# A graph-attention and quantised-FFN kernel: the FFN stage rebuilt, its bf16 rows transposed by DMA

## The chip, the cores and the metric

The kernel runs on one core of one Trainium2 chip. The metric is the device time of one execution in microseconds (us). The kernel before takes 2268.39 us, the median of 3 runs (2267.18 to 2269.72).

## The reference

`x` has 10000 rows (nodes) of 768 float32 values; 5000 edges are given as `src` and `dst`. Two steps follow each other, each with a residual:

```python
x = x + _L0_gnn_ref(_layernorm(x), Wsrc, bsrc, Wdst, bdst, attn, ln_w, ln_b, on_w, on_b, src, dst)
x = x + _L0_ffn_ref(_layernorm(x)[None], w1, b1, alpha_w1, alpha_a1, w2, b2, alpha_w2, alpha_a2)[0]
```

The first is a two-layer graph attention, each layer closed by a layer norm, and a last layer norm. The second is a small quantised FFN with 48 hidden units:

```python
xq = round(clip(x0 / mean(alpha_a1), -8, 7))
x1 = gelu((xq @ wq1.T) * alpha_w1 * mean(alpha_a1) + b1)      # 48 columns, wq1 quantised the same way
hq = round(clip(clip(x1, -10, 10) / mean(alpha_a2), -8, 7))
x2 = (hq @ wq2.T) * alpha_w2 * mean(alpha_a2) + b2            # back to 768 columns
```

## The kernel before

The program is one function, `gat_and_quantised_ffn`, with five stages in a row. Each engine has its own instruction stream; semaphores order them, and all engines meet at the end of a stage (`end_phase`).

1. Preparation: weights are split into two half-precision parts, edge lists are sorted, biases and the FFN weights are laid out. SyncE (SP) issues the small loads, ScalarE (ACT) the large ones.
2. Norm stage: 40 blocks of 256 rows (2 per partition, `G = 2`). For every row it computes what a node without edges gets: the norms one after another, with the rows written to `h_table` (for the edges) and to `x_table` (the FFN's input). VectorE (DVE) applies the norms, ACT sums squares for the moments (line 704), TensorE (PE) adds the residual in PSUM (lines 593 and 595). Norms of different blocks run at one time: at step i the first norm works on block i, the second on i-2, the third on i-4, the last write on i-6.
3. and 4. `edge_layer`, twice: 40 tiles of 127 edges, with gathers and scatters issued by GpSimd (POOL), projections by PE (line 1087), softmax and norms by DVE and ACT. The second layer (`final`) also adds the gathered input row (line 1056) and scatters to `x_table` (line 1071).
5. FFN stage, from line 730 on: 40 blocks of 256 rows again. In step i of the loops that `pipeline` writes out,
   - SP issues the load of block i+2 from `x_table` into one of 8 buffers `X` (line 763) and the store of block i-5 to `out` (line 767). The load waits until the store of the block that had the buffer before (i-6, issued by SP just before) has landed: `wait(eng, s_out[b.slot(8)], b.turn(8) * 16)`.
   - DVE takes the statistics of block i (lines 886 to 893), then clips and rounds block i-1 (897, 900), then quantises the hidden values of block i-3 (905 to 913).
   - POOL makes scale and shift of block i (792 to 798) and adds the FFN's result to the residual for block i-5 (788).
   - PE transposes the rounded rows of block i-2 in 12 pieces of 128x128 (814), multiplies block i-3 by `w1T` (822) and block i-4 by the three bf16 parts of W2 (832, 12 matmuls).
   - ACT applies scale and shift (849, block i-1), copies the transposes out of PSUM (857), applies Gelu (864) and copies the FFN's result out of PSUM (871).

`total`, `minus`, `square`, `rstd` hold row sums, negated means, squared deviations and reciprocal roots. `stat_table` holds first moments of rows for the edges.

Of the kernel before, what the change touches and what calls it, by code (L numbers as in the profile page):

```python
# [10 lines left out]
P = 128  # L11
# [78 lines left out]
def gat_and_quantised_ffn(nc, x, src, dst, Wsrc, bsrc, Wdst, bdst, attn, ln_w, ln_b, on_w, on_b,  # L90
# [8 lines left out]
    HALF = D // 2  # L99
    EPT = P - 1  # L100
# [31 lines left out]
    x_table = nc.dram_tensor("x_table", [N, D], F32, kind="Internal").ap()  # L132
    stat_table = nc.dram_tensor("stat_table", [N, 2], F32, kind="Internal").ap()
# [5 lines left out]
    with ctx:  # L139
# [3 lines left out]
        ones3 = sb("ones3", [3, P], BF16)  # L143
        onesz = sb("onesz", [3, P], BF16)
        bias = sb("bias", [3, 2 * L + 1, D], BF16)
# [5 lines left out]
        w1T = sb("w1T", [P, KC, F], BF16)  # L151
        w2p = sb("w2p", [65, 3, D], BF16)
        step1, step2 = sb("step1", [P, 2]), sb("step2", [P, 2])
        aw1, b1c = sb("aw1", [F, 2]), sb("b1c", [F, 2])


        with ExitStack() as scope:
# [47 lines left out]
            w2T, w2rest = sb("w2T", [65, D]), sb("w2rest", [65, D])  # L205
# [9 lines left out]
            def _(eng):  # L215
# [9 lines left out]
                eng.wait_ge(s_wzero, 1)  # L225
                for t, v in ((w1_in[:, :], w1), (w2_in[:, :, :], w2.rearrange("(c p) f -> p c f", p=P)),
                             (a1_row[:, :], replicated(alpha_a1, P, D)), (a2_all[:, :], replicated(alpha_a2, P, F)),
                             (aw1[:, 0:1], alpha_w1.unsqueeze(1)), (b1c[:, 0:1], b1.unsqueeze(1)),
# [33 lines left out]
                for part in range(3):  # L262
                    for j in range(2 * L + 1):
                        eng.dma_start(bias[part:part + 1, j, :], bias_row[j:j + 1, part, :]).then_inc(s_bplace, 16)
                eng.wait_ge(s_key, 16)
                eng.wait_ge(s_bplace, 16 * 3 * (2 * L + 1))

            @block.gpsimd
            def _(eng):
# [4 lines left out]
                eng.memset(ones3[:, :], 1.0).then_inc(s_wzero, 1)  # L274
                eng.memset(onesz[:, :], Z_SCALE).then_inc(s_wzero, 1)
# [55 lines left out]
            def _(eng):  # L331
# [20 lines left out]
                eng.activation(w1T[:, :, :], p_w1[:, 0:KC * 64].rearrange("p (c f) -> p c f", f=64)[:, :, 0:F],  # L352
                               ACT.Copy).then_inc(s_ca, 1)
                eng.wait_ge(s_ct, 2)
                eng.wait_ge(s_w, 128)
# [6 lines left out]
            def _(eng):  # L362
# [97 lines left out]
                eng.wait_ge(s_w, 128)  # L460
# [13 lines left out]
                link(eng.reciprocal(b1c[:, 1:2], aw1[:, 0:1]))  # L474
                eng.wait_ge(s_cd, 7)

                link(eng.tensor_scalar(w1_q[:, :], w1_in[:, :], b1c[:, 1:2], QN, ALU.mult, ALU.max))
# [4 lines left out]
                link(eng.tensor_tensor(aw1[:, 1:2], aw1[:, 0:1], step1[0:F, 0:1], ALU.mult))  # L482
# [12 lines left out]
                eng.wait_ge(s_ca, 2)  # L495
# [17 lines left out]
        with ExitStack() as scope:  # L513
# [4 lines left out]
            total = sb("total", [P, 2, 3, G])  # L518
            minus = sb("minus", [P, 2, 3, G])
            square = sb("square", [P, 2, 3, G])  # L520
            var = sb("var", [P, 2, 4 * G])
            vlog = sb("vlog", [P, 2, 4 * G])
            root = sb("root", [P, 2, 4 * G])
            tmp = sb("tmp", [P, 2, 4 * G])
            rstd = sb("rstd", [P, 2, 4 * G])
            stat = sb("stat", [P, 2, G, 2])
            junk_sum = ps("junk_sum", [P, 2, 2, 512])
            junk_sq = sb("junk_sq", [P, 6, D], BF16)
# [7 lines left out]
            s_stat, s_stout = sem("n_stat"), [sem(f"n_stout{j}") for j in range(2)]  # L536
            block = scope.enter_context(nc.Block())
            LEAD, TAIL = 2, 6
# [9 lines left out]
            def _(eng):  # L548
# [5 lines left out]
                def body(i):  # L554
# [12 lines left out]
                    if (b := i.of(-2)).inside(NB):  # L567
# [4 lines left out]
                            s_stout[b.slot(2)], 16)  # L572

# [5 lines left out]
                for j in range(2):  # L579
                    eng.wait_ge(s_stout[j], 16 * len(range(j, NB, 2)))  # L580

            @block.tensor
            def _(eng):

                def body(i):
                    if (b := i.of(-5)).inside(NB):
# [4 lines left out]
                        for g in range(G):  # L591
                            for h in range(2):
                                eng.matmul(pX[:, g, h, 0:HALF], onesz[:, :], bias[:, 2 * L, h * HALF:(h + 1) * HALF],  # L593
# [8 lines left out]
            def _(eng):  # L602
# [6 lines left out]
                def body(i):  # L609
                    q, p, n = i.slot(2), (i.r - 1) % 2, i.n  # L610
                    if (b := i.of(-6)).inside(NB):
# [5 lines left out]
                        for g in range(G):  # L617
# [4 lines left out]
                                pX[:, g, :, 0:HALF], ALU.mult, ALU.add)  # L622
# [35 lines left out]
                    if (b := i.of(-2)).inside(NB):  # L658
                        eng.wait_ge(s_stat, b.n + 1)
# [70 lines left out]
        with ExitStack() as scope:  # L730
# [44 lines left out]
            def _(eng):  # L775
                eng.memset(power[:, :], -0.5).then_inc(s_pow, 1)
                for j in range(2):
                    eng.memset(HQ[j][:, :], 0.0).then_inc(s_pow, 1)
# [598 lines left out]
```

## Time and profile before

| | |
|---|---|
| median of 3 runs | 2268.39 us |
| the profiled execution | 2267.59 us |
| its span in the profile | 2265.9 us |
| granted TensorE clock, mean | 0.814 |
| busy: PE / DVE / ACT / POOL | 1812.4 / 1928.4 / 1280.5 / 783.1 us |
| moved by DMA | 277.07 MB, mean 122 GB/s |

Times in the rows count from the start of the span. An engine's busy time doesn't say that it sets the pace; what it waits for, and what waits for it, does. `SPq` and `POOLq` rows are the DMAs that SP and POOL issue, with the time that the issue itself took; "to landing" is from issue to the last byte's semaphore. The stages lie at 0 to 42 us, 42 to 586, 586 to 1280, 1280 to 1962 and 1962 to 2266, read roughly from the timeline.

### The profile page before, as it was taken

Reading aid. Unit: us, or ns where it says so; the run is one execution under the profiler, and the core shown is the slowest. Engines: PE = TensorE matmul, PEld = TensorE weight load, DVE = VectorE, ACT = ScalarE, POOL = GpSimd, SP = SyncE. Lnnn points to the kernel's source line nnn. Section 1 sums busy time; section 2 is a strip of 40 time slices with the busy share of each in tenths; the row PEclk is TensorE's granted clock in tenths of the full one; section 3 lists DMA queues with packets and bytes.
Section 4 is the critical chain, followed back from the end, with each engine's and each line's share of the span. In section 5 each row is a group of like instructions: output and inputs, shape, how many; then the busy total and the mean of one; then the engine's idle time right before and its main releaser. Section 6 shows DMA issues by size and latency. Waiting matters only on the chain. (4 is left out here: it accounts for less than half of the span.)

```text
span 2265.9 us, 32666 instructions
## 1 busy us (share of the span) xinstructions
PE 1812.4 (80%) x9219; PEld 961.1 (42%) x9219; DVE 1928.4 (85%) x3929; ACT 1280.5 (57%) x2962; POOL 783.1 (35%) x872
## 2 busy tenths in 40 slices
PE   0166666666699999999996499999999994088988
PEld 0011111212255555555553255555555552044544
DVE  6599999999368998989998269999999999399996
ACT  3566666664145555555555146666666665277775
POOL 0000000000344434344321214444445542278886
PEclk9975555555699999999998699999999997565555
DMA  5656565552322222222220323334434432446663
GB/s 184 203 194 194 182 208 183 192 182 98 111 75 63 66 75 75 73 79 74 76 57 26 117 62 76 89 95 101 102 96 111 99 86 58 153 160 237 229 223 127
DMA packets 85115, 277.07 MB, mean 122 GB/s; under 512 B 24039, under 2 KB 35216, under 8 KB 84962
## 3 DMA queue, kind: packets, MB, share of 16 engines
q1 hardware_dynamic: 53986, 165.60, 21.7%
q0 software_dynamic: 27520, 100.26, 16.6%
q10 hardware_dynamic: 3456, 9.44, 1.2%
q8 instruction: 63, 1.03, 0.2%
q14 instruction: 90, 0.74, 0.1%
HBM read 161.18 MB, written 123.78 MB: 126 GB/s over the span
## 5 line engine op out<-in xcount | busy, mean ns | idle before, releaser
L1087 PE MATMUL L_pZ<-W,L_hT 128*128 128x384 f16 x5760 | 995.5, 327 | 2.2 <-issue 2.2
L1087 PEld LDWEIGHTS L_pZ<-W,L_hT 128*128 128x128 f16 x5760 | 538.5, 98 | 392.3 <-issue 62.4
L595 PE MATMUL pX<-X,ident 128*128 128x384 f32 x320 | 261.4, 920 | 0.0
L593 PE MATMUL pX<-bias,onesz 3*128 3x384 bf16 x160 | 78.5, 490 | 224.5 <-DVE Y L619 191.7
L1026 POOL MEMSET L_GA<- 1x768 f32 x2 | 1.5, 727 | 594.3 <-POOLq L121 594.3
L1173 ACT ACTIVATE L_HS<-L_pZ 128x384 f32<-128x384 f32 x160 | 77.6, 486 | 209.3 <-PE L_pZ L1087 206.5
L1224 DVE SCALAR_TENSOR_TENSOR L_hT<-L_pT,L_hT 128x768 f16<-128x768 f32 x160 | 151.8, 949 | 38.5 <-ACT L_hT L1149 38.4
L593 PEld LDWEIGHTS pX<-bias,onesz 3*128 3x128 bf16 x160 | 15.7, 98 | 396.9 <-issue 249.8
L1149 ACT ACTIVATE L_hT<-L_pT 128x768 f16<-128x768 f32 x160 | 129.8, 811 | 80.7 <-PE L_pT L1102 75.9
L1193 ACT ACTIVATE L_GA<-L_pA,L_rs 128x96 f32<-128x96 f32 x720 | 168.4, 350 | 0.6
L704 ACT ACTIVATE junk_sq<-Y,minus 128x768 bf16<-128x768 f32 x160 | 147.0, 920 | 6.8 <-DVE minus L660 6.8
L1071 POOL DMA_INDIRECT h_table<-L_U,L_idx_o x40 | 46.5, 1162 | 299.8 <-DVE L_U L1326 292.8
L704 ACT ACTIVATE junk_sq<-X,minus 128x768 bf16<-128x768 f32 x80 | 74.1, 927 | 129.8 <-DVE minus L660 129.8
L832 PE MATMUL fpO<-w2p,fHQ 65*128 65x384 bf16 x480 | 145.0, 484 | 2.0 <-ACT fOC L871 2.0
L788 POOL TENSOR_TENSOR fX<-fOC,fX 128x1536 f32<-128x1536 f32 x40 | 137.5, 3437 | 19.6 <-ACT fOC L871 19.3
L1056 POOL DMA_INDIRECT L_U<-in_x_dram,L_idx_r x40 | 77.2, 1930 | 184.7 <-DVE L_U L1334 181.4
L814 PE MATMUL fpT<-identb,fXQ 128*128 128x128 bf16 x480 | 56.0, 303 | 93.8 <-DVE fXQ L900 93.8
L1210 ACT ACTIVATE L_ZC<-L_pZ 128x384 f32<-128x384 f32 x80 | 39.3, 492 | 160.5 <-PE L_pZ L1087 160.5
L1158 ACT ACTIVATE L_VHI<-L_HS 128x776 f16<-128x776 f32 x80 | 68.0, 851 | 75.4 <-DVE L_HS L1246 75.4
L886 DVE BATCH_NORM_STATS2 f_stats<-fX 128x6 f32<-128x384 f32 x160 | 77.6, 547 | 38.5 <-DMA fX<-x_table 29.2
L1083 PE MATMUL L_pZ<-bias,ones 3*128 3x384 bf16 x320 | 105.5, 330 | 3.3 <-issue 3.3
L1102 PE MATMUL L_pT<-ident,L_XS 128*128 128x128 f32 x480 | 66.9, 276 | 50.5 <-DMA L_XS<-h_table,L_idx_s 34.9
(199 smaller groups left out, 3792.9 us busy)
## 6 DMA issues: line engine op xcount, KB each, us to landing
X<-in_x_dram SPq DMA_DIRECT2D x39, 768.0 KB, 6.2
h_table<-Y SPq DMA_DIRECT2D x39, 768.0 KB, 3.5
x_table<-Y SPq DMA_DIRECT2D x39, 768.0 KB, 4.3
fX<-x_table SPq DMA_DIRECT2D x39, 768.0 KB, 4.3
out_dram<-fX SPq DMA_DIRECT2D x39, 768.0 KB, 3.3
L_KR<-tile_rows SPq DMA_DIRECT2D x80, 64.0 KB, 3.2
stage<-in_L_gnn_Wsrc_dram ACTq DMA_DIRECT2D x12, 384.0 KB, 4.8
stage<-in_L_gnn_Wdst_dram ACTq DMA_DIRECT2D x12, 384.0 KB, 3.9
```

Source lines behind the costliest of these rows:

```text
L593: eng.matmul(pX[:, g, h, 0:HALF], onesz[:, :], bias[:, 2 * L, h * HALF:(h + 1) * HALF], start=True, stop=False)
L595: op = eng.matmul(pX[:, g, h, 0:HALF], ident[:, :], X[c][:, g, h * HALF:(h + 1) * HALF], start=False, stop=True)
L704: op = eng.activation(junk_sq[:, 2 * level + g, :], rows_in[b.slot(8)][:, g, :], ACT.Square, bias=minus[:, q, level, g:g + 1], accum_out=s ...
L788: eng.tensor_tensor(xb[:, :, :], OC[b.slot(2)][:, :, :], xb[:, :, :], ALU.add).then_inc(s_fin, 1)
L832: op = eng.matmul(pO[:, g, h, 0:HALF], HQ[q][:, g * P:(g + 1) * P], w2p[:, part, h * HALF:(h + 1) * HALF], start=part == 0, stop=part == 2)
L886: op = eng.bn_stats(stats[:, q, g, h, :], X[c][:, g, h * HALF:(h + 1) * HALF])
L1083: eng.matmul(pZ[:, h, 0:HALF], ones3[:, :], bias[:, side, h * HALF:(h + 1) * HALF], start=start, stop=False, skip_group_check=True)
L1087: op = eng.matmul(pZ[:, h, 0:HALF], hT[side][part][:, c * P:(c + 1) * P], W[side][wpart][:, c, h * HALF:(h + 1) * HALF], start=False, stop ...
L1149: eng.activation(halves(hT[side][0][:, :]), pT[:, :, 0:HALF], ACT.Copy, scale=H_SCALE).then_inc(s_hi[side], 1)
L1173: eng.activation(HS[t.slot(4)][:, h * HALF:(h + 1) * HALF], pZ[:, h, 0:HALF], ACT.Copy, scale=Z_SCALE).then_inc(s_hscopy, 1)
L1193: op = eng.activation(GA[q][:, a:z], pA[:, bank, a - bank * VH:z - bank * VH], ACT.Copy, scale=rs[:, q, h:h + 1])
L1224: eng.scalar_tensor_tensor(halves(hT[side][1][:, :]), pT[:, :, 0:HALF], H_SCALE, halves(hT[side][0][:, :]), ALU.mult, ALU.subtract).then_i ...
```

## The change

The FFN stage no longer takes statistics. Their source is a new table, `ffn_table` (scale and shift per row), that the norm stage and the second edge layer write beside `x_table`. POOL has no work left in the FFN stage; the residual is added by DVE directly from PSUM. The three bf16 parts of W2 become two matmuls, since the hidden values stand twice, in partitions 0 to 47 and 64 to 111, and three rows of ones carry b2's parts. The transposes leave PE: SP issues two DMA transposes per block, [128 x 768] bf16 from `XQ` to `XT`. `XT` has four buffers now. The bias matmuls elsewhere contract over 15 rows in place of 3.

```diff
 FFN stage, SP
                     if (b := i.of(2)).inside(NB):
-                        wait(eng, s_out[b.slot(8)], b.turn(8) * 16)
+                        c, n = b.slot(8), parts(b)
+                        wait(eng, s_out[c], b.turn(8) * 16)
                         ... load of X, as before
+                        eng.dma_start(FS[c][0:n, :, :].rearrange("p g d -> p (g d)"),
+                                      node_rows(ffn_table, b)).then_inc(s_x[c], 16)
+                    if (b := i.of(-1)).inside(NB):
+                        c = b.slot(4)
+                        wait_apart(eng, s_passed, (s_q, b.n + 1))
+                        for g in range(G):
+                            eng.dma_start(XT[c][:, :, g * P:(g + 1) * P], XQ[b.slot(2)][:, g, :],
+                                          transpose=True).then_inc(s_xt[c], 16)
                     if (b := i.of(-5)).inside(NB):
                         eng.wait_ge(s_fin, b.n + 1)
                         ... store to out, as before
 FFN stage, POOL: the whole loop (lines 788 to 798) is removed
 FFN stage, PE
-                    if (b := i.of(-2)).inside(NB):
-                        ... 12 transposes into pT
                     if (b := i.of(-3)).inside(NB):
-                        eng.wait_ge(s_xt, b.n + 1)
+                        eng.wait_ge(s_xt[b.slot(4)], b.turn(4) * 16 * G + 16 * G)
...
-                                for part in range(3):
-                                    op = eng.matmul(pO[:, g, h, 0:HALF], HQ[q][:, g * P:(g + 1) * P],
-                                                    w2p[:, part, h * HALF:(h + 1) * HALF], start=part == 0,
-                                                    stop=part == 2)
+                                eng.matmul(pO[:, g, h, 0:HALF], HQ[q][0:FF + 3, g * P:(g + 1) * P],
+                                           w2a[:, h * HALF:(h + 1) * HALF], start=True, stop=False)
+                                op = eng.matmul(pO[:, g, h, 0:HALF], HQ[q][0:F, g * P:(g + 1) * P],
+                                                w2b[:, h * HALF:(h + 1) * HALF], start=False, stop=True)
 FFN stage, ACT: the copies of pT (857) and pO (871) are removed; scale and shift
                     now for block i (waits for X and FS, and s_q of block i-2)
+                            op = eng.activation(Y[q][:, g, :], X[c][:, g, :], ACT.Identity, bias=FS[c][:, g, 0:1],
+                                                scale=FS[c][:, g, 1:2])
 FFN stage, DVE: bn_stats, bn_aggr and var (886 to 893) are removed
+                    if (b := i.of(-5)).inside(NB):
+                        xb = X[b.slot(8)]
+                        eng.wait_ge(s_o, b.n + 1)
+                        for g in range(G):
+                            op = eng.tensor_tensor(xb[:, g, :]..., pO[:, g, :, 0:HALF], xb[:, g, :]..., ALU.add)
+                        op.then_inc(s_fin, 1)
...
-                        wait(eng, s_tr, b.n - 1)
+                        if not b.fixed or b.r >= 2:
+                            d = b.of(-2)
+                            eng.wait_ge(s_xt[d.slot(4)], d.turn(4) * 16 * G + 16 * G)
                         ... rounding into XQ; then 3 operations on HG in place of 4
 Norm stage
-            LEAD, TAIL = 2, 6
+            LEAD, TAIL = 2, 7
+                    SP: store of ffn_stat to ffn_table for block i-7
                                 pX[:, g, :, 0:HALF], ALU.mult, ALU.add)
+                                ... the same with accum_out=total[:, q, 3, g:g + 1]
-                    for level, b in ((0, i), (1, i.of(-2)), (2, i.of(-4))):
+                    for level, b in ((0, i), (1, i.of(-2)), (2, i.of(-4)), (3, i.of(-6))):
+                    ACT, block i-7: scale, then the two shifts, into ffn_stat
 edge_layer, second layer only
-    LEAD, TAIL, TURN = 3, 7, 8
+    LEAD, TAIL, TURN = 3, 9 if layer else 7, 8
+                POOL: scatter of so to ffn_table for tile i-8
+                ACT: a third ACT.Square (tile i-7); two small copies into so (tile i-8); after the root
+            if final and (t := i.of(-6)).inside(ET):
+                eng.wait_ge(s_xr[t.slot(4)], t.turn(4) * 16 + 16)
+                eng.activation(junk_sum[:, :], U[t.slot(4)][:, :], ACT.Copy, accum_out=total[:, q, 2:3])
+                DVE: before the first write of U, a wait for the squares (s_sq)
 Preparation
+                SP: aw1 and b1c loaded a second time, for partitions 64 to 111, ahead of the edge tables;
+                six DMAs that place w2a and w2b after the wait for s_cd 21
```

## Rows read from the trace of the kernel before

**Rows 1.** Busy time by stretch: start:end length, engine busy (instructions), PE clock, DMA share, GB/s.
```profile
1300.00:1900.00 600.00, 595.28 (x3640) 349.01 (x3638) 551.73 (x1131) 361.36 (x908) 256.08 (x281) 1.00 0.37 90
2001.50:2218.00 216.50, 194.69 (x943) 107.69 (x942) 197.56 (x410) 164.97 (x222) 187.40 (x157) 0.58 0.63 226
```

**Rows 2.** Timeline of SP in the FFN stage: start, length, queue, line, DMA.
```profile
1962.69 4.32 SPq L763 DMA_DIRECT2D fX<-x_table  x8
...
2000.77 0.33 SPq L763 DMA_DIRECT2D fX<-x_table  x1
...
2195.91 0.33 SPq L763 DMA_DIRECT2D fX<-x_table  x1
2196.64 0.34 SPq L767 DMA_DIRECT2D out_dram<-fX  x1
2202.75 0.33 SPq L763 DMA_DIRECT2D fX<-x_table  x1
...
2217.82 0.30 SPq L763 DMA_DIRECT2D fX<-x_table  x1
2218.17 45.43 SPq L767 DMA_DIRECT2D out_dram<-fX  x8
```

**Rows 3.** Waits of SP, 2000 to 2240 us: line, releaser, us in total, times, longest.
```profile
SPq L763 <- DMA out_dram<-fX: 115.4, 32, 7.0
```

**Rows 4.** DMA issues, 2001.5 to 2218 us: KB each, median us to landing.
```profile
out_dram<-fX SPq DMA_DIRECT2D x31, 768.0 KB, 3.3
```

**Rows 5.** Groups of instructions, 1940 to 2266 us: count, busy us, mean ns.
```profile
L788 POOL TENSOR_TENSOR fX<-fOC,fX 128x1536 f32<-128x1536 f32 x40 | 137.5, 3437 | 19.6 <-ACT fOC L871 19.3
L900 DVE TENSOR_SCALAR fXQ<-fY 128x1536 bf16<-128x1536 f32 x40 | 38.4, 960 | 1.6
L910 DVE TENSOR_SCALAR fHG<-fHG 48x256 f32<-48x256 f32 x40 | 11.4, 285 | 1.4
```

**Rows 6.** The page's group of a DVE operation that reads 768 columns from PSUM.
```profile
L1224 DVE SCALAR_TENSOR_TENSOR L_hT<-L_pT,L_hT 128x768 f16<-128x768 f32 x160 | 151.8, 949 | 38.5 <-ACT L_hT L1149 38.4
```

**Rows 7.** DMA queues (packets, MB, share of 16 engines), 2001.5 to 2218 us, then 1955 to 1985 us.
```profile
q1 hardware_dynamic: 8928, 48.76, 62.3%
...
q1 hardware_dynamic: 1152, 6.29, 52.9%
```

**Rows 8.** The same for stretches in which SP moves small pieces: 20 to 40, then 1400 to 1800 us.
```profile
q1 hardware_dynamic: 543, 0.13, 3.2%
...
q1 hardware_dynamic: 5024, 1.90, 2.6%
```

**Rows 9.** DMA issues, 700 to 1200 us: KB each, median us to landing.
```profile
L_HS<-L_GA SPq DMA_DIRECT2D x32, 3.0 KB, 1.6
```

**Rows 10.** Timeline of one step of the norm stage, ACT and DVE.
```profile
502.85 0.94 ACT L704 ACTIVATE junk_sq<-X,minus 128x768 bf16<-128x768 f32 x1 [3.48 <-DVE minus L660]
...
508.29 0.18 ACT L704 ACTIVATION_READ_ACCUMULATOR junk_sq<-Y,minus 128x1 f32 x1
...
510.78 0.16 DVE L638 TENSOR_SCALAR var<-square 128x2 f32<-128x2 f32 x1
...
514.98 0.94 ACT L704 ACTIVATE junk_sq<-X,minus 128x768 bf16<-128x768 f32 x1 [3.48 <-DVE minus L660]
```

**Rows 11.** Timeline of one step of the second edge layer, ACT, DVE and POOL.
```profile
1606.10 0.92 ACT L1163 ACTIVATE L_junk_sq<-L_U,L_minus 128x768 bf16<-128x768 f32 x1
...
1612.25 2.10 ACT L1193 ACTIVATE L_GA<-L_pA,L_rs 128x96 f32<-128x96 f32 x9
...
1609.57 0.95 DVE L1270 SCALAR_TENSOR_TENSOR L_U<-L_EX,L_XD 128x768 f32<-128x768 f32 x1
...
1604.80 1.96 POOL L1056 DMA_INDIRECT L_U<-in_x_dram,L_idx_r  x1 [4.86 <-DVE L_U L1334]
```

**Rows 12.** DMA issues of the page: KB each, median us to landing.
```profile
L_U<-in_x_dram,L_idx_r POOLq DMA_INDIRECT x40, 6.0
stat_table<-stat SPq DMA_DIRECT2D x39, 2.0 KB, 3.8
```

More of the change, by code:

```diff
@@ L706, in body @@
                                                     accum_out=square[:, q, level, g:g + 1])
-                    if op is None:
-                        eng.sem_inc(s_sq, 1)
-                    else:
+                    if op is not None:
                         op.then_inc(s_sq, 1)
+                    if (b := i.of(-7)).inside(NB):
+                        eng.wait_ge(s_new, n + 5)
+                        wait(eng, s_fout[b.slot(2)], b.turn(2) * 16)
+                        op = eng.activation(ffn_stat[:, b.slot(2), :, 1], rstd[:, q, 4 * G:5 * G], ACT.Copy,
+                                            scale=step1[:, 1:2])
+                        op.then_inc(s_fr, 1)
+                        eng.wait_ge(s_fr, b.n + 1)
+                        for g in range(G):
+                            op = eng.activation(ffn_stat[:, b.slot(2), g, 0:1], minus[:, 1 - q, 3, g:g + 1], ACT.Copy,
+                                                scale=ffn_stat[:, b.slot(2), g, 1:2])
+                        op.then_inc(s_ffn, 1)
                 pipeline(eng, body, 0, NB, LEAD, TAIL, 8)
@@ L963, in edge_layer @@
     rs = sb(name("rs"), [P, 2, H])
[L964 to L971 removed]
+    total = sb(name("total"), [P, 2, NL])
+    minus = sb(name("minus"), [P, 2, NL])
+    square = sb(name("square"), [P, 2, NL])
+    var = sb(name("var"), [P, 2, NL])
+    vlog = sb(name("vlog"), [P, 2, NL])
+    root = sb(name("root"), [P, 2, NL])
+    tmp = sb(name("tmp"), [P, 2, NL])
+    rstd = sb(name("rstd"), [P, 2, NL])
     pZ = ps(name("pZ"), [P, 2, 512])
@@ L989, in edge_layer @@
                          "y", "o0", "x1"))
-    s_minus, s_sq, s_var, s_ln, s_root, s_t, s_new = (one(n) for n in (
-        "minus", "sq", "var", "ln", "root", "t", "new"))
+    s_minus, s_sq, s_var, s_ln, s_root, s_t, s_new, s_sr, s_so, s_xsum = (one(n) for n in (
+        "minus", "sq", "var", "ln", "root", "t", "new", "sr", "so", "xsum"))
+    s_soput = [one(f"soput{j}") for j in range(4)]
     block = scope.enter_context(nc.Block())
@@ L1076, in _ @@
             eng.wait_ge(s_put[j], 16 * len(range(j, ET, 4)))
+            if final:
+                eng.wait_ge(s_soput[j], 16 * len(range(j, ET, 4)))
     @block.tensor
@@ L1082, in product @@
         def product(side, h, start):
-            eng.matmul(pZ[:, h, 0:HALF], ones3[:, :], bias[:, side, h * HALF:(h + 1) * HALF], start=start,
+            eng.matmul(pZ[:, h, 0:HALF], pick[:, 2 * layer + side, :], bias[:, h * HALF:(h + 1) * HALF], start=start,
                        stop=False, skip_group_check=True)
@@ L1167, in body @@
                                         accum_out=square[:, p, 1:2])
+                if final and (t := i.of(-7)).inside(ET):
+                    op = eng.activation(junk_sq[:, 2, :], U[t.slot(4)][:, :], ACT.Square, bias=minus[:, p, 2:3],
+                                        accum_out=square[:, p, 2:3])
                 op.then_inc(s_sq, 1)
+            if final and (t := i.of(-8)).inside(ET):
+                c = t.slot(4)
+                eng.wait_ge(s_new, t.n + 4)
+                wait(eng, s_soput[c], t.turn(4) * 16)
+                eng.activation(so[:, c, 1:2], rstd[:, p, 2:3], ACT.Copy, scale=inv_step).then_inc(s_sr, 1)
+                eng.wait_ge(s_sr, t.n + 1)
+                eng.activation(so[:, c, 0:1], minus[:, q, 2:3], ACT.Copy, scale=so[:, c, 1:2]).then_inc(s_so, 1)
             if (t := i).inside(ET):
```

269 lines of the change are left out of this document (121 added, 148 removed).

## The prediction

> **What bounds the kernel now.** I went from the table of busy time by stretch to the stages that the change touches. In the second edge layer PE is busy 595 of 600 us, at the full clock, with DVE close behind at 552 [rows 1]; what is added to ACT there costs only what it makes those two wait for. The FFN stage is the one that is rebuilt. It lasts from 1962.7 us to the end of the span, 303.2 us [rows 2]. In its middle part DVE is busy 198 of 216.5 us, POOL 187 and PE 195 [rows 1], so that three engines look like the bound, and all three are relieved.
>
> The timeline of SP and its waits show a fourth [rows 2, 3]. From block 8 on, each load waits until the store that SP issued just before it has landed: 115.4 us of waiting in 32 loads, 3.6 us each [rows 3]. The first load of this kind is issued at 2000.77, the last (block 39) at 2217.82: 31 intervals of 7.00 us [rows 2]. A store with a clear queue lands 3.3 us after its issue [rows 4]. But where DVE and POOL have already done their part, so that the store is issued right behind the load, it lands later, since the load's data is ahead of it: load at 2195.91, store at 2196.64, next load at 2202.75, a round of 6.84 us [rows 2]. The next round is 7 us again, and there the engines are ahead of SP. The DMA share says what a round is made of: 62.3% of 7.00 us is 4.36 us of data [rows 7]; the other 2.5 us of the 6.84 are issue and latency that nothing fills, since SP has nothing else in flight. So the round load, store, landing, load takes about 6.84 us with infinitely fast engines. It is only 0.16 us below the present pace, and the change leaves it in place.
>
> **The FFN stage after the change.** DVE loses its statistics and gains the residual: two reads of 768 columns of PSUM at about 0.95 us [rows 6], the clip and the rounding, 1536 values each at 0.96, three operations on the hidden values at 0.29 [rows 5]; together 1.90 + 1.92 + 0.87 = 4.7 us, with semaphores 4.9. POOL's 3.44 us per block go [rows 5]. PE loses 12 transposes and 4 of 12 wide matmuls, ACT two copies. All are below 5 us per block, against 7.00 now.
>
> The round of SP gets longer. It now holds the load, the 16-byte-per-partition load of `FS`, two transposes, and the store, all on one queue, and the store's landing still releases the next load. Since the engines are 2 us per block faster than the round, the values that the transposes and the store wait for (`s_q`, `s_fin`) are ready when SP comes to them; what counts is the time of the data. The transposes move 2 x 196.6 KB. No transpose by DMA is in this trace, so I bound it. From below: in the burst of eight loads at the stage's start 6.29 MB take 52.9% of 30 us, 15.9 us or 396 GB/s [rows 7], which gives 0.50 us for one transpose. From above: six blocks of 128 columns one after another, each like a small DMA from SBUF to SBUF that lands after 1.6 us [rows 9], 9.6 us. Between them stands the price of small pieces. A 128-column block has rows of 256 bytes, so that one [128 x 768] transpose would be 768 such pieces, 48 for each of 16 engines. In the two stretches in which SP moves pieces of 240 and 378 bytes on average, one takes 3.2% of 16 x 20 us / 543 = 19 ns, and 2.6% of 16 x 400 us / 5024 = 33 ns [rows 8]; that makes 0.9 to 1.6 us. I take 1.0 us, by the row that is nearest in size. `FS` is 128 pieces, 0.15 to 0.26 us by the same rows; I take 0.2. Its issue and those of the transposes (some 0.35 us each if they are like the others [rows 2]) run beside the load's data.
>
> The new round is 6.84 + 0.2 + 2 x 1.0 = 9.0 us, with 7.3 (6.1 for the round's base where load and store overlap better, plus 1.2) and 10.3 as ends. 31 rounds take 279 us, against 217. Ahead of the first round (38.1 us) the chain for block 0 is shorter by the statistics but has the transposes' landing in it: I take 36. After the last load (48.1 us) nothing gates; eight stores follow at the engines' pace of 4.9 us: about 37. The stage is 36 + 279 + 37 = 352 us, +49 (with 7.3: 299, -4; with 10.3: 392, +89).
>
> The Trainium skill has two prices for the transposes. "DMA: Bandwidth & Descriptors" (section "Latency and other measured facts") gives a measured effective 261 GB/s for a DMA transpose whose middle dimension isn't contiguous; as an estimate that is 0.75 us each, and the sum would end at about 2315 us. The burst's 396 GB/s is above it, and no row here shows a transpose.
>
> **The other stages.** Norm stage: ACT sums squares for four norms in place of three. Six squares end 5.6 us after 502.85; eight would end at 510.3, and DVE asks for them at 510.78, after two more reads of an accumulator [rows 10]. That is hidden with 0.5 us to spare; the reads and the wider small operations are on DVE's path, 0 to 0.2 us per step of 12.1; I take 0.1, together 4 us. If the cover fails it costs the excess in each of 40 steps. At the stage's end the last block's moments follow its rows: negated mean, two squares, logarithm, root, three small operations of ACT and a small store that lands after 3.8 us [rows 12], in place of a large store: +4 us.
>
> Second edge layer: a third square of 0.92 us ends at 1608.9; DVE's new wait stands ahead of its write of `U` at 1609.57 [rows 11], and behind it are queued all of DVE's later operations. The sum of the gathered row stands in ACT ahead of 1612.25; the gather issued at 1604.80 lands 6.0 us later, at 1610.8 [rows 11, 12]. It moves ACT's next group by 1 us, whose users in PE come later. Zero in the steady part, at most 0.3 us in 40 steps; if a gather came 2 us late in every step, ACT would hold PE and it would cost 20 us or more. At its end the last tile needs the sum, a square, the root and another scatter: +5 us. Preparation: two loads ahead of the edge tables, +1 us; the placing of W2 lies beside the splitting of the weights. Together +14 (range 8 to 35).
>
> **Sum.** 2267.6 (the profiled execution, within 1 us of the median of the runs) + 49 + 14 = 2330 us.
>
> **Rivals.** (1) Dear transposes. If the blocks are moved one after another, or each piece costs more than a plain one, a transpose takes 2 to 9.6 us. At 3 us the round is 13.0, the stage 36 + 404 + 37 = 477, the kernel 2455 us; it decides from 1.6 us each. For it: rows 8 and 9, where small pieces cost far more than their bytes; against it: pieces spread over 16 engines hide each other's latency. The Trainium skill's "VectorE: DVE Perf Modes" (section "The three transpose paths") is on this side: 1309 ns for one 128x128 bf16 block by DMA, 390 ns by TensorE. Twelve in a row would be an estimated 15.7 us per block of rows, a round of 22.7 us and a kernel of about 2755 us.
>
> (2) Faster. If the store need not queue behind load and transposes (their data goes side by side over the engines), the round is issue alone plus one landing: 0.33 + 0.35 + 2 x 0.35 + 0.35 + 3.3 = 5.0 us, and the engines' 4.9 us set the pace. The stage is 36 + 155 + 37 = 228, -75, the kernel 2207 us. It decides below a round of 7.0 us, where the stage gains just what the other stages lose. For it: engines relieved by a third; against it: the round of 6.84 us with a store right behind its load [rows 2].
>
> (3) No change: a round of 6.8 to 7.1 us, with transposes at the burst's rate and half hidden: 2264 to 2273 us.
>
> **Chances.** Forecast, round of 7.3 to 10.3 us, 2274 to 2375 us: 0.55. Dear transposes, above 2375: 0.24. Faster by over 0.2%, about what a measurement of this kernel can tell from no change: 0.14. Within 0.2%: 0.07. Slower is 0.55 + 0.24 = 0.79. The range reaches into both neighbours: from 2240, leaving some 0.1 of the fast case out, to 2480, leaving 0.1 of the dear one.
>
> **What would show it.** In the changed kernel's SP timeline each load in the middle of the FFN stage follows the store's landing, with the interval equal to the round, and "load waits for store" grows; DVE, PE and ACT are busy for 55% or less of that part; POOL is idle. The interval minus 7.0 is the price of the transposes. The norm stage keeps its 12.1 us step [rows 10], and PE in the edge layer stays without waits. I am wrong if stores land within 4 us though transposes are ahead of them, or if DVE waits for `XT` or PE for the transposes while SP has no wait for a store, which would be latency in place of data.

## The result, and the profile after

The changed kernel takes 2293.19 us, the median of 4 runs (2290.78 to 2293.76), beside 2267.78 us of the kernel before on the same chip: a ratio of 1.0112, 95% interval 1.0095 to 1.0130. It is slower, as forecast, but by 25 us and not by 62.

The page of the kernel after (span 2291.8 us): the chain that ended last by line, and three groups of the FFN stage.

```profile
DMA out_dram<-fX 6%; SPq L808 4%; SPq L799 1%; SPq L801 1%; PE fpO L843 0%; PE fpO L841 0%; DVE fX L880 0%; DMA fXT<-fXQ 0%; DMA fS<-ffn_table 0%; PE fpH L832 0%; ACT fY L859 0%; DVE fXQ L891 0%; DVE fY L886 0%; SPq L812 0%; DVEq L773 0%
...
L832 PE MATMUL fpH<-fXT,w1T 128*112 128x256 bf16 x240 | 61.0, 427 | 170.4 <-DMA fXT<-fXQ 170.4
...
L859 ACT ACTIVATE fY<-fX,fS 128x768 f32<-128x768 f32 x80 | 77.8, 1020 | 148.4 <-DMA fS<-ffn_table 144.8
...
L880 DVE TENSOR_TENSOR fX<-fpO,fX 128x768 f32<-128x768 f32 x80 | 72.9, 952 | 68.9 <-PE fpO L843 68.9
```

PE, DVE and ACT each have less to do in the FFN stage, and each waits for something: PE for the DMA transposes, ACT for the load, DVE for PE. The chain is the landing of the stores (6% of the span) and SP's queue, where the issue of the transposes (L808) is the largest part (4%). The residual on DVE costs 952 ns per 768 columns, as taken from [rows 6].

Busy time by stretch, after (columns as in [rows 1]): the second edge layer, then the middle of the FFN stage.

```profile
1300.00:1900.00 600.00, 597.34 (x3659) 350.90 (x3657) 551.82 (x1131) 427.12 (x1105) 297.89 (x312) 1.00 0.39 89
2014.00:2230.00 216.00, 132.82 (x381) 53.74 (x380) 126.05 (x194) 68.09 (x82) 0.00 (x0) 0.50 0.82 246
```

Against [rows 1], DVE's share of the FFN's middle fell from 91% to 58% and POOL's from 87% to nothing; PE is at 61%, with every matmul at the lower of its two clock levels (0.50, 1.2 GHz). None of these engines is busy throughout. In the edge layer ACT gained 66 us in 600 and PE is still busy 597 of them.

SP's waits from 1950 us to the end, after (columns as in [rows 3]).

```profile
SPq L799 <- DMA out_dram<-fX: 111.7, 32, 5.3
...
SPq L812 <- DVE fX L880: 15.1, 4, 5.2
```

All 32 gated loads wait for a store, 3.5 us each, and only 4 of 40 stores wait for the engines' result: what the engines and the transposes' latency do ends earlier.

SP's timeline, after (columns as in [rows 2]): the first load of the stage, the first that waits for a store, one round in the middle, and the last load.

```profile
1976.08 0.34 SPq L799 DMA_DIRECT2D fX<-x_table  x1
...
2008.77 0.33 SPq L799 DMA_DIRECT2D fX<-x_table  x1
...
2121.98 0.34 SPq L799 DMA_DIRECT2D fX<-x_table  x1
...
2122.96 2.65 SPq L808 DMA_TRANSPOSE fXT<-fXQ  x2
2125.82 0.41 SPq L812 DMA_DIRECT2D out_dram<-fX  x1
2129.98 0.34 SPq L799 DMA_DIRECT2D fX<-x_table  x1
...
2255.56 0.30 SPq L799 DMA_DIRECT2D fX<-x_table  x1
```

The same shape as before: a load, what else SP has, the store, and a wait for the store's landing. The round is (2255.56 - 2008.77) / 31 = 7.96 us, against 7.00. The stage starts at 1976.08, 13.4 us later than before, and lasts 315.7 us, 12.5 more. What stands out is the issue: the two transposes keep SP's queue for 2.65 us, so that the store goes out 3.84 us after the load. In exchange it lands sooner than a store right behind a load does.

DMA queues and issues of the kernel after, 2030 to 2230 us (columns as in [rows 7] and [rows 4]).

```profile
q1 hardware_dynamic: 52172, 49.55, 82.6%
...
out_dram<-fX SPq DMA_DIRECT2D x26, 768.0 KB, 3.9
...
fXT<-fXQ SPq DMA_TRANSPOSE x50, 4.2
```

### The profile page after: what moved, and what is told of

It reads as the page before. It is cut to its first block and busy times, and to the rows that moved or that the text cites. A ratio compares the mean times of both kernels' runs of the same rounds, so it can differ in the third digit from the quotient of the medians.

```text
span 2291.8 us, 31322 instructions
## 1 busy us (share of the span) xinstructions
PE 1754.3 (77%) x8579; PEld 900.8 (39%) x8579; DVE 1860.4 (81%) x3745; ACT 1351.5 (59%) x3329; POOL 605.1 (26%) x715
## 5 line engine op out<-in xcount | busy, mean ns | idle before, releaser
L621 PE MATMUL pX<-bias,pick 15*128 15x384 bf16 x160 | 77.7, 486 | 230.2 <-DVE Y L647 197.6
L736 ACT ACTIVATE junk_sq<-Y,minus 128x768 bf16<-128x768 f32 x240 | 220.5, 920 | 6.9 <-DVE minus L692 6.9
L832 PE MATMUL fpH<-fXT,w1T 128*112 128x256 bf16 x240 | 61.0, 427 | 170.4 <-DMA fXT<-fXQ 170.4
L621 PEld LDWEIGHTS pX<-bias,pick 15*128 15x128 bf16 x160 | 15.7, 98 | 399.9 <-issue 252.1
L859 ACT ACTIVATE fY<-fX,fS 128x768 f32<-128x768 f32 x80 | 77.8, 1020 | 148.4 <-DMA fS<-ffn_table 144.8
L880 DVE TENSOR_TENSOR fX<-fpO,fX 128x768 f32<-128x768 f32 x80 | 72.9, 952 | 68.9 <-PE fpO L843 68.9
L832 PEld LDWEIGHTS fpH<-fXT,w1T 128*112 128x112 bf16 x240 | 44.6, 208 | 186.2 <-DMA fXT<-fXQ 112.8
L1087 PE MATMUL L_pZ<-bias,pick 15*128 15x384 bf16 x320 | 105.6, 330 | 3.6 <-issue 3.6
```

What stands on the lines that cost most here:

```text
L621: eng.matmul(pX[:, g, h, 0:HALF], pick[:, 2 * L, :], bias[:, h * HALF:(h + 1) * HALF], start=True, stop=False)
L736: op = eng.activation(junk_sq[:, 2 * level + g, :], rows_in[b.slot(8)][:, g, :], ACT.Square, bias=minus[:, q, level, g:g + 1], accum_out=s ...
L832: op = eng.matmul(pH[:, 0:NT], w1T[:, c, :], XT[b.slot(4)][:, c, :], start=c == 0, stop=c == KC - 1)
L859: op = eng.activation(Y[q][:, g, :], X[c][:, g, :], ACT.Identity, bias=FS[c][:, g, 0:1], scale=FS[c][:, g, 1:2])
L1087: eng.matmul(pZ[:, h, 0:HALF], pick[:, 2 * layer + side, :], bias[:, h * HALF:(h + 1) * HALF], start=start, stop=False, skip_group_check=True)
```

## The experiments

Each kernel was run beside the kernel before on the same chip, whose median was 2266.92 to 2268.34 us there; the ratios go by these. "Round" is the interval from the first load that waits for a store to the last, over 31 (in kernels with a looser gate, from the load of the same block). "Ahead" is from the stage's first load to the first such load, "behind" from the last load to the end of the span.

| kernel | median us | ratio to before (95%) | round | ahead | behind |
|---|---|---|---|---|---|
| before | 2267.78 | 1 | 7.00 | 38.1 | 48.1 |
| after | 2293.19 | 1.0112 (1.0095 to 1.0130) | 7.96 | 32.7 | 36.2 |
| 1 transposes by TensorE | 2251.52 | 0.9933 (0.9917 to 0.9950) | 6.90 | 27.1 | 36.3 |
| 2 plain copies | 2296.89 | 1.0137 (1.0120 to 1.0154) | 8.07 | 32.4 | 35.7 |
| 3 issued by ACT | 2290.73 | 1.0106 (1.0089 to 1.0123) | 7.82 | 37.0 | 33.2 |
| 4 four transposes | 2379.63 | 1.0491 (1.0474 to 1.0509) | 10.17 | 43.7 | 43.9 |
| 5 one transpose | 2294.57 | 1.0113 (1.0092 to 1.0133) | 8.10 | 31.5 | 35.9 |
| 6 store first | 2267.94 | 0.9997 (0.9985 to 1.0009) | 7.16 | 30.2 | 38.3 |
| 7 load later | 2235.49 | 0.9863 (0.9847 to 0.9880) | 5.99 | 36.1 | 37.1 |
| 8 both | 2250.98 | 0.9923 (0.9901 to 0.9946) | 6.55 | 37.6 | 35.7 |
| 9 before, load later | 2268.50 | 1.0008 (0.9997 to 1.0019) | 6.88 | 41.8 | 49.4 |
| 10 TensorE, load later | 2189.92 | 0.9657 (0.9641 to 0.9673) | 4.78 | 28.1 | 38.5 |

The theory is that SP's round sets the pace and that the transposes' data lengthens it. Its rivals: the time that their issue takes on SP; the transposing itself; the transposes' own latency, in the way of PE.

### 1. The rebuilt stage with transposes by TensorE

```diff
 SP:  the two DMA transposes are removed
 PE:
+                    if (b := i.of(-2)).inside(NB):
+                        ... 12 transposes of XQ into pT, as before the change
 ACT:
+                    if (b := i.of(-2)).inside(NB):
+                        ... two copies of pT into XT, as before the change
```

> The changed kernel with the transposes done by TensorE and copied out of PSUM by ScalarE, as in the kernel before; everything else of the rebuilt FFN stays. This is the rebuild alone. If the round load, store, landing sets the pace, it is 6.84 us plus 0.2 for the scale table, as in the kernel before (7.00): the FFN stage gains only at its ends, about 12 us, and the tables cost 13 in the other stages: 2265 to 2272 us. If the engines set the pace (DVE's 4.9 us per block), the stage falls by some 70 us and the kernel takes about 2205 us.

Measured: 2251.52 us, a round of 6.90. SP's timeline in the middle, and its waits from 2060 to 2160 us:

```profile
2096.37 0.34 SPq L800 DMA_DIRECT2D fX<-x_table  x1
...
2097.43 0.35 SPq L806 DMA_DIRECT2D out_dram<-fX  x1
2103.32 0.33 SPq L800 DMA_DIRECT2D fX<-x_table  x1
```

```profile
SPq L800 <- DMA out_dram<-fX: 77.5, 15, 5.7
```

The landing of its stores, over the same stretch:

```profile
out_dram<-fX SPq DMA_DIRECT2D x15, 768.0 KB, 5.5
```

The rest of the change, without the DMA transposes, gains 0.7%; it can't gain more, since SP's round stands at 6.90 us with every engine idle part of the time. This is the 6.84 us that was read from one round of before [rows 2]. The DMA transposes in TensorE's place add 41.7 us: 31 x 1.06 = 32.9 in the rounds, 5.6 ahead of the first gated load, and 3.1 by which the stage starts later. That last part is scatter between executions: the ten kernels that share the code ahead of the stage start it between 1971.7 and 1978.6 us. A transpose of [128 x 768] thus costs 1.06 / 2 = 0.53 us of a round.

### 2. The same data without transposing

The pieces of 256 bytes stay, but land untransposed; the transposing is left out.

```diff
-                            eng.dma_start(XT[c][:, :, g * P:(g + 1) * P], XQ[b.slot(2)][:, g, :],
-                                          transpose=True).then_inc(s_xt[c], 16)
+                            eng.dma_start(XT[c][:, :, g * P:(g + 1) * P], XQ[b.slot(2)][:, g, :].rearrange(
+                                "p (c n) -> p c n", c=KC)).then_inc(s_xt[c], 16)
```

> The changed kernel with each DMA transpose replaced by a plain DMA of the same 196.6 KB in the same pieces of 256 bytes (six blocks of 128 columns per row), so the FFN's hidden values are wrong: the transposing is left out. It measures issue and data apart. Issue should fall from 1.3 us to about 0.35 us each. Theory 2 (data): if the data cost 1.0 us each, as the DMA share says, the sum of the prediction, 6.84 + 0.2 + 2.0 = 9.0 us, would hold or the round stays at 7.9. Theory 1 (issue): the round falls, by up to 1.9 us to 6.1 us if nothing queues and to about 7.1 us if the store queues behind the load as before: 2235 to 2266 us.

Measured: 2296.89 us, a round of 8.07. SP's timeline:

```profile
2097.32 0.34 SPq L799 DMA_DIRECT2D fX<-x_table  x1
...
2098.38 1.32 SPq L808 DMA_DIRECT2D fXT<-fXQ  x2
2099.96 0.82 SPq L812 DMA_DIRECT2D out_dram<-fX  x1
2105.45 0.34 SPq L799 DMA_DIRECT2D fX<-x_table  x1
```

Copies cost (8.07 - 6.90) / 2 = 0.58 us each, no less than transposes: transposing as such costs nothing here. And their issue takes 1.3 us for both where the transposes' takes 2.65, yet the round isn't shorter. The store goes out 2.64 us after the load in place of 3.84 and waits for the difference behind the data. So with two transposes a round pays for the data, and the issue lies beside it. This holds if a plain copy's data costs what a transpose's does; kernel 3, with the transposes themselves, tests it without that condition.

### 3. The transposes issued by ACT

```diff
 SP:  the two DMA transposes are removed
 ACT, behind Gelu:
+                    if (b := i.of(-1)).inside(NB):
+                        c = b.slot(4)
+                        wait_apart(eng, s_passed, (s_q, b.n + 1))
+                        for g in range(G):
+                            eng.dma_start(XT[c]..., XQ[b.slot(2)][:, g, :], transpose=True).then_inc(s_xt[c], 16)
```

> The changed kernel with the two DMA transposes issued by ScalarE behind its Gelu, not by SP between load and store; same transfers, another queue. Data theory: the transposes' 1.06 us of data can fall into the 1.97 us in which SP's queue is empty; the round is between 6.90 us (the rebuild without DMA transposes) and 7.2 us (as with the store issued first): 2258 to 2268 us. Issue theory: the same 2.6 us leave SP's chain, but the store lands later, 5.5 us instead of 3.9: about 6.9 us. If the round stays at 7.96 us, the transposes delay the store by whichever queue they come.

Measured: 2290.73 us, a round of 7.82. SP's timeline, and the transposes' queue and the stores from 2060 to 2160 us:

```profile
2106.28 0.34 SPq L799 DMA_DIRECT2D fX<-x_table  x1
...
2107.41 0.35 SPq L805 DMA_DIRECT2D out_dram<-fX  x1
```

```profile
q10 hardware_dynamic: 20881, 5.13, 29.6%
...
out_dram<-fX SPq DMA_DIRECT2D x13, 768.0 KB, 6.5
```

SP is free of the 2.65 us and the store goes out 1.1 us after the load, as in kernel 1, but it lands after 6.5 us and not after 5.5. The two kernels differ by the transposes' data, which is worth about 1 us per round here too (7.82 against 6.90). The transposes are on a queue of their own (q10) and still delay the store. The profile counts both queues on the same 16 DMA engines, with a share of 0.92 together; that these are what the store waits for is the plain reading, and no run tests it by itself. Taking the issue off SP gave 7.96 - 7.82 = 0.14 us of a round. The last rival, the transposes' latency in PE's way, was answered by the waits of the kernel after: hardly a store waits for the engines.

### 4. Four transposes per block

Each block is transposed a second time, into tiles that nothing reads.

```diff
-                        for g in range(G):
-                            eng.dma_start(XT[c]..., transpose=True).then_inc(s_xt[c], 16)
+                        for tile in (XT[c], XU[c]):
+                            for g in range(G):
+                                eng.dma_start(tile..., transpose=True).then_inc(s_xt[c], 16)
```

> The changed kernel with each of the two transposes issued a second time, into a tile that nobody reads: four in a round. Data theory: each costs what the first two did, (7.96 - 6.90) / 2 = 0.53 us: a round of 9.0 us and about 2328 us. Issue theory: SP needs 1.3 us per transpose; the load's data covered the first two (a plain copy with half the issue time gave no shorter round), but with four the store is issued 6.5 us after the load and lands 4.0 us later: a round of 10.5 us and about 2372 us.

Measured: 2379.63 us, a round of 10.17. SP's timeline:

```profile
2101.62 0.34 SPq L800 DMA_DIRECT2D fX<-x_table  x1
...
2102.70 2.58 SPq L810 DMA_TRANSPOSE fXT<-fXQ  x2
2105.32 2.62 SPq L810 DMA_TRANSPOSE fXU<-fXQ  x2
2108.15 0.42 SPq L814 DMA_DIRECT2D out_dram<-fX  x1
2111.78 0.34 SPq L800 DMA_DIRECT2D fX<-x_table  x1
```

The second pair costs 2.21 us where the first cost 1.06. Now the store goes out 6.5 us after the load and the next load follows 3.6 us later: the data has drained during the issues, a store with a clear queue is all that is left to wait for, and the issue is the bound. The price of data doesn't carry over from two to four.

### 5. One transpose of twice the size

```diff
-            XT = [sb(f"fXT{j}", [P, KC, NT], BF16) for j in range(4)]
+            XT = [sb(f"fXT{j}", [P, G * KC, P], BF16) for j in range(4)]
-                        for g in range(G):
-                            eng.dma_start(XT[c][:, :, g * P:(g + 1) * P], XQ[b.slot(2)][:, g, :],
-                                          transpose=True).then_inc(s_xt[c], 16)
+                        eng.dma_start(XT[c][:, :, :], XQ[b.slot(2)][:, :, :].rearrange("p g d -> p (g d)"),
+                                      transpose=True).then_inc(s_xt[c], 16)
 PE reads XT[...][:, c::KC, :]
```

> One DMA transpose of [128 x 1536] per block in place of two of [128 x 768]; the data is the same. In the profile of the changed kernel the two are issued in 2.6 us together, and between them, the store and the next load a round is 7.96 us. Theory D (the round pays for the transposes' data, the issue is hidden beside the load's data): the round stays at 7.9 to 8.0 us and the time at 2287 to 2299, whatever the one issue takes. Theory I (the round pays for the issue, and the issue is a price per instruction): the one issue takes about 1.3 us, the round falls by up to 1.3 us to 6.7 to 7.3, and the time is 2253 to 2275. If the issue goes by size it stays at 2.6 us and the run can't part the two theories; it then says only that the price isn't one per instruction.

Measured: 2294.57 us, a round of 8.10. SP's timeline:

```profile
2098.40 0.34 SPq L799 DMA_DIRECT2D fX<-x_table  x1
...
2099.47 2.35 SPq L807 DMA_TRANSPOSE fXT<-fXQ  x1
2102.07 0.66 SPq L811 DMA_DIRECT2D out_dram<-fX  x1
2106.30 0.34 SPq L799 DMA_DIRECT2D fX<-x_table  x1
...
2259.90 1.43 SPq L807 DMA_TRANSPOSE fXT<-fXQ  x1
```

One issue of 1536 columns takes 2.35 us in the middle of the stage, two of 768 take 2.65. But that is no price by size: five of the 40 issues, four of them without a full load right ahead, take 1.39 to 1.62 us, while the pairs of the kernel after take 2.55 us or more everywhere. The one instruction by itself costs little more than one of half its size (1.3), and behind a load it stretches to 2.35; why, no run shows. In the round it was hardly shorter than the two, so this run can't part data from issue. The round is no shorter for the 0.3 us.

### 6. The store ahead of the transposes

```diff
 SP, in each step after the load:
+                    if (b := i.of(-5)).inside(NB):  ... the store
                     if (b := i.of(-1)).inside(NB):  ... the two transposes
-                    if (b := i.of(-5)).inside(NB):  ... the store
```

> The changed kernel with one edit in SP's FFN loop: the store of block i-5 is issued ahead of the two transposes of block i-1, right behind the loads. Theory 1 (issue): a round of 7.96 us is SP's own time from load to store, 3.9 us of which 2.6 are the issue of the two transposes, and then 4.1 us until the store has landed. The transposes' issue now falls into the wait for the landing, and the round shrinks to that of the kernel before with a store right behind its load, 6.84 us, plus 0.2 for the scale table: about 7.1 us. 31 rounds save 27 us: 2266 us. Theory 2 (data, as predicted): the round is the data on the queue plus a fixed latency, whatever the order; it stays at 7.9 to 8.0 us and the kernel at 2293 us.

Measured: 2267.94 us, level with before. SP's timeline, and its waits from 2060 to 2160 us:

```profile
2101.99 0.36 SPq L805 DMA_DIRECT2D out_dram<-fX  x1
2102.47 4.71 SPq L812 DMA_TRANSPOSE fXT<-fXQ  x2
2107.91 0.34 SPq L799 DMA_DIRECT2D fX<-x_table  x1
```

```profile
SPq L799 <- DMA out_dram<-fX: 8.6, 14, 1.1
```

Out of the store's way, the transposes cost 7.16 - 6.90 = 0.26 us per round. The wait for the store falls from 3.5 us per load to 0.6, but it isn't saved: behind a load and a store the issue of the same two transposes takes 4.2 to 4.9 us, and SP is held by that. The order gives back 25 us; what stays is a round of about 7 us.

### 7. The gate loosened

The load of a buffer is issued one step later, so that the store that it waits for is a round older.

```diff
-                    if (b := i.of(2)).inside(NB):
+                    if (b := i.of(1)).inside(NB):
                         c, n = b.slot(8), parts(b)
                         wait(eng, s_out[c], b.turn(8) * 16)
```

> The changed kernel with the load of block i+1 in place of i+2 in step i, so that it waits for a store issued two rounds before, not for the one just issued. Both theories say that the landing leaves the round. What is left is the largest of SP's issue (about 4.3 us), the engines (4.9 us) and the DMA data (82.6% of 7.96 us, 6.6 us). Theory 1 and 2: round of 6.6 to 6.9 us, DMA share above 0.9, 2252 to 2260 us. If instead the round stays near 8 us, the wait for the landing was not what held it.

Measured: 2235.49 us, a round of 5.99, faster than expected. Busy time, and all of SP's waits, from 2060 to 2160 us:

```profile
2060.00:2160.00 100.00, 82.98 (x232) 31.86 (x232) 75.62 (x118) 40.78 (x51) 0.00 (x0) 0.50 1.10 327
```

```profile
SPq L64 <- DVE fXQ L891: 9.0, 13, 1.7
```

(L64 is the helper by which SP waits ahead of the transposes.)

With the same transposes, one constant takes 58 us out. No load waits for a store any more, and each round is 7.96 - 5.99 = 1.97 us shorter, of the 3.5 us that SP had waited. The DMA share is now 1.10: the packets' times sum to more than the time of the 16 engines, so the share is not a fraction of capacity. That is where the expected 6.6 us of data came out too high. What bounds the 5.99 us was not parted: the data moves at 327 GB/s, PE is busy 83% at the lower clock, and SP waits for DVE's rounding 0.5 us per round.

### 8. Store first and the gate loosened

The edits of 6 and 7 together.

> The gate is loosened (the load of a buffer waits for a store one step older) and the store is issued ahead of the two transposes. With the gate in place the order alone was worth 0.8 us per round; with the gate loosened and the old order a round was 5.99 us and SP waited for no store. Theory Q (without the gate the queue is always full and 1.97 MB per round set the pace, so the order of the issues doesn't matter): round 5.9 to 6.1 us, time 2228 to 2243, no difference from the kernel with the gate alone loosened. Theory O (the order also matters there, since the latency of the transposes or of the store is in the loop of the engines): round about 5.2 us, time about 2210.

Measured: 2250.98 us, a round of 6.55, longer than both theories had it and worse than with the gate alone loosened. SP's timeline:

```profile
2095.07 0.36 SPq L805 DMA_DIRECT2D out_dram<-fX  x1
2095.55 4.87 SPq L812 DMA_TRANSPOSE fXT<-fXQ  x2
2100.63 0.41 SPq L799 DMA_DIRECT2D fX<-x_table  x1
...
2101.76 0.36 SPq L805 DMA_DIRECT2D out_dram<-fX  x1
```

Both theories were wrong. SP waits for nothing; it issues almost without a pause, and 3.2 to 5.4 us of each round (4.87 in the one shown) are the issue of two transposes behind a load and a store. The order that helps under the gate hurts without it. What makes the issue long when much data is ahead was not separated from the amount of data.

### 9. The kernel before with the gate loosened

```diff
 kernel before, FFN stage, SP
-                    if (b := i.of(2)).inside(NB):
+                    if (b := i.of(1)).inside(NB):
```

> The kernel before with one edit, the load of block i+1 in place of i+2. Its round was 7.00 us, the round with idle engines 6.84 us, DVE busy 6.4 us of it. If the gate of the store's landing and the engines were close to a tie, taking the gate away leaves the engines: 6.6 to 6.8 us, and a kernel of 2256 to 2264 us. If the gate alone held it, the round falls towards the data's 4.9 us and the kernel to about 2205 us. If the engines alone, nothing changes: 2268 us.

Measured: 2268.50 us, no change (0.9997 to 1.0019). SP's waits and the busy times over the stretch of [rows 1]:

```profile
SPq L767 <- POOL fX L788: 185.5, 32, 6.4
```

```profile
2001.50:2218.00 216.50, 188.08 (x943) 105.00 (x942) 197.53 (x410) 164.21 (x221) 187.47 (x157) 0.61 0.64 228
```

SP no longer waits for a store, it waits for POOL's residual: in the kernel before the gate and the engines were within 0.12 us of each other. The page of the kernel before names the one that held it, in the chain that ended last:

```profile
DVE 8%; issue 4%; PE 1%; POOL 0%; ACT 0%; DMA 0%; POOLq 0%; DVEq 0%
```

The FFN stage is 13% of that span, and the chain through it is DVE's work and short gaps between engines; landings of transfers have 0% in it, and SP's queue isn't there. The gate lay just below. Neither alone could gain much in the round (6.88 here, 6.90 in kernel 1, from 7.00); the change relieved the engines and kept the gate.

### 10. Transposes by TensorE and the gate loosened

The edits of 1 and 7 together.

> The rebuilt FFN with TensorE transposes (as in the run before last) and the load of block i+1 in place of i+2, so that no load waits for the store just issued. From the runs so far a round is the data that streams without a stop (5.99 us with the two DMA transposes, measured with the later load) plus 1.97 us in which nothing is in flight after the store's landing. Without transposes the data are 6.90 - 1.97 = 4.93 us. Data theory: the round falls to the next limit, DVE's 4.9 us or PE, busy 5.7 us per block here: 5.0 to 6.0 us, 2195 to 2225 us, below both kernels and below the DMA-transposing one with the same later load (2235 us). If the gap is not what the later load takes away, the round stays at 6.9 us and the kernel at 2251 us.

Measured: 2189.92 us, 3.4% faster than before and 4.5% than after, and below what was expected. Busy time from 2060 to 2160 us, and the chain that ended last:

```profile
2060.00:2160.00 100.00, 85.92 (x541) 48.42 (x538) 93.25 (x147) 79.45 (x106) 0.00 (x0) 0.87 0.92 323
```

```profile
DVE 3%; PE 3%; DMA 2%; ACT 1%; issue 1%; SPq 0%; DVEq 0%; ACTq 0%
```

DVE is busy 93% and the round is 4.78 us, near the 4.9 us that DVE's work was summed to: here the rebuild pays. Steps in which DVE has no gap take 4.51 us (stores at 2099.68, 2104.19 and 2108.70); the rest of the mean is not DVE's alone, as the chain goes through PE and the landing of loads too, and the data moves at 323 GB/s, nearly the 327 of kernel 7. PE's granted clock is 0.87 in this stretch; with DMA transposes it was 0.50, PE being busy 61% (after) or 83% (kernel 7). Under the same loose gate the kernel with DMA transposes is 5.99 - 4.78 = 1.21 us per round slower, its lower clock included. This is the version to keep.

## Why the prediction was right in direction and too high in size

**What bounds the kernel.** Right for the changed kernel, which is what the sum needs. Forecast: a round of load, store, landing of about 6.84 us, left in place by the change. Kernel 1 has it at 6.90, and kernel 7 shows the gate to be the bound of the changed kernel. For the kernel before the gate was second: without it nothing is gained (kernel 9), and its chain goes through DVE.

**The engines' work.** Right: DVE was summed to 4.9 us, and kernel 10, where DVE is busy 93%, runs at 4.78, and at 4.51 where DVE has no gap.

**The transposes' price in the round.** This is the step that failed. The sum took 1.0 us each, above the burst's rate (0.50) on account of their small pieces; measured is 0.53 each, at that lower end. The round came out at 7.96 us and not 9.0, inside the range of 7.3 to 10.3. 31 x (9.0 - 7.96) = 32 us of the 37 us by which the forecast was too high are this term. About 0.14 of the 1.04 is the base (6.84 + 0.2 against 6.90), the rest the price. In the round the small pieces came out at about what their bytes cost: 196.6 KB in 0.53 us is 371 GB/s, beside 396 in the burst of [rows 7].

The reading of [rows 8] was not at fault. In kernel 3 the transposes have q10 to themselves: 29.6% of 16 x 100 us for 20881 packets is 23 ns each, between the 19 and 33 ns taken, and 48 of them are 1.09 us. What failed is that the sum added this packet time to the round in full, and the round grew by half of it. The share of 1.10 in kernel 7 shows that packet times overlap. Whether the other half overlapped so, or ran while nothing else was in flight, stays open; kernels 7 and 10, with the loose gate, differ by 0.60 us per transpose.

The Trainium skill's "DMA: Bandwidth & Descriptors" (section "Latency and other measured facts") has 261 GB/s for such a transpose, as an estimate 0.75 us each. The round grew by 0.53 us each, and for the round the measurement decides; it is an addition to a round that also moves other data, and no run shows a transpose's time by itself. By "VectorE: DVE Perf Modes" (section "The three transpose paths"), 1309 ns per 128x128 block, six blocks would be an estimated 7.9 us; the trace has them landed 4.2 us after their issue, load's data ahead of them included, so they don't pass one after another at that price.

**The issue.** Taken at 0.35 us each, as for a load; it was 1.3. The chain that ended last has it with 4% of the span, some 90 us, and yet it cost next to nothing, because the load's data drained meanwhile: halved in kernel 2, the round is no shorter, and off SP's queue in kernel 3, it is 0.14 us shorter. A share of the chain is not what its removal gives. It was luck that the bound was data: kernel 4 has the second pair at 2.21 us, nearly all issue.

**Ahead and behind.** Forecast 36 and 37 us; measured 32.7 and 36.2.

**The other stages.** Forecast +14; measured 13.4 at the stage's start (9 to 16 over the ten kernels that share this code). The norm stage, at its steady step:

```profile
498.97 0.16 DVE L666 TENSOR_SCALAR var<-square 128x2 f32<-128x2 f32 x1
...
511.12 0.17 DVE L666 TENSOR_SCALAR var<-square 128x2 f32<-128x2 f32 x1
```

```profile
509.62 0.92 ACT L736 ACTIVATE junk_sq<-Y,minus 128x768 bf16<-128x768 f32 x1
```

The step is 12.15 us, against 12.13 of [rows 10] (502.85 to 514.98), and ACT's last square ends at 510.54, 0.6 us before DVE asks: the cover of 0.5 us held. The first edge layer began 4.9 us later than before, where preparation and norm stage had been given 9; the two edge layers took the other 8.5, where 5 were given. The sum is right by two misses that cancel, which is luck. The second arises at the end of the second edge layer: PE's last matmul there comes 3.7 us later (1915.44 against 1911.71), but the last scatter to `x_table` 9.1 (1962.18 against 1953.11), and one to `ffn_table` follows at 1966.50. The last tiles are a row of gather, landing and scatter on POOL, which now takes some 10 us per tile in place of 9, with one more scatter in it. No run tests this.

**The rivals.** Dear transposes: not so; it needed 1.6 us each. Faster, since the store need not queue: it does queue, as kernels 2 and 3 have it landing after 5.3 and 6.5 us, against 3.3 of [rows 4]. No change: it missed by 0.9 us per round; it had the price of the data right and wrongly hid half of it.

**What would show it.** The round grew, but SP's waits for a store did not: 111.7 us against 115.4, since the transposes' issue now fills a part of the round ahead of the store. DVE at 58% and PE at 61% were above the 55% given. One sign was badly chosen: a store that lands within 4 us though transposes are ahead was to speak against the reason, and it landed in 3.9. The issue of 2.65 us stood between load and store and let the data drain. A landing time counts from the issue, and what delays the issue shortens it; only the whole round has the price.

## What to carry to other kernels

When a queue's round of load, store and wait sets the pace, look at the order and the distance of its gate before moving work between engines: here one constant was worth 58 us and the relief of three engines 16. In the kernel before, bound by DVE's chain, the same constant was worth nothing. Price a DMA in such a round by its bytes, not by the packet times of the profile, then add up the issue times on the queue as a second bound, and expect that the larger of the two holds: it was the first with two transposes and the second with four. A transfer that an engine could do instead competes with the transfers that are already in the round; here it did so from another queue too.

## What was unexpected of the hardware

- The issue of a DMA transpose of [128 x 768] bf16 takes 1.3 us of its queue, four times that of a 768 KB load (0.34). One of 1536 columns takes 1.4 us at its shortest and 2.35 behind a load, and one of 768 stretches to 2.3 us with a load and a store ahead of it.
- A DMA transpose adds no more to the round than a plain copy in the same 256-byte pieces: 0.53 and 0.58 us.
- The DMA share of a stretch can be above 1 (1.10 at 327 GB/s), while 0.82 at 246 GB/s left a quarter of the time to be had (1.97 of 7.96 us).
